# A fused four-layer graph network: the node and edge work of the first pass in another order on TensorE, ScalarE, VectorE and the store queue

## What was changed

The lists of stages in `first_pass` are put in another order; no arithmetic is added or taken away.

- TensorE: the mixed product (`mul_mix`) goes from third place to sixth, behind ranking, `mul_h1` and `turn_s`; the turn of the own rows (`turn_d`) goes from first place to behind it, and from PSUM bank 6 to bank 5.
- VectorE: `scale_x1` and `scale_y2` go from lag 2, in eighth and tenth place, to lag 3, in first and second place; `take_h1` goes from lag 3 to lag 2; the others change places.
- ScalarE: the same stages with the same lags in another order; the squares of the mixed product (`sp1`) come last.
- The store of h1 is asked for at lag 3 instead of 4.

```diff
 # SyncE
-("n", 4, store(k.tab[0], H1R, h1r, h1_out)), ("n", 4, store(k.tab[2], X2R, x2, x2_out)),
+("n", 3, store(k.tab[0], H1R, h1r, h1_out)), ("n", 4, store(k.tab[2], X2R, x2, x2_out)),

 # TensorE
 def mul_h1(g, h, b):                       # mul_h2 alike
-    clear(g, 1, (xdt, "e", 1, 1), (h2t, "n", 1, 0))
+    clear(g, 1, (h2t, "n", 1, 0))
 def turn_d(g, h, b):
     pe.wait_ge(own_arrived[b], (h + 1) * 32)
-    clear(g, 1, (h2t, "n", 1, 0), (xdt, "e", 1, 0))
-    turn_e(B[6], XD[b], d_turned)
+    clear(g, 1, (joined, "e", 2, 0), (xdt, "e", 1, 0))
+    turn_e(B[5], XD[b], d_turned)
 def mul_a(g, h, b):
-    clear(g, 2, (joined, "e", 2, 0))
+    clear(g, 2, (xdt, "e", 1, 1), (joined, "e", 2, 0))
-run(pe, ("e", 1, turn_d), ("n", 1, turn_x), ("n", 2, mul_mix), ("n", 2, turn_h1), ("e", 1, turn_s),
-    ("n", 1, mul_h1), ("e", 2, rank), ("n", 1, mul_h2), ("e", 1, mul_b), ("e", 2, mul_a))
+run(pe, ("n", 1, turn_x), ("n", 2, turn_h1), ("e", 2, rank), ("n", 1, mul_h1), ("e", 1, turn_s),
+    ("n", 2, mul_mix), ("e", 1, turn_d), ("n", 1, mul_h2), ("e", 1, mul_b), ("e", 2, mul_a))

 # ScalarE
-copy_d = on(XDT, B[6], d_turned, xdt, ACT.Copy, [b_mul])
-run(act, ("e", 4, relu_h), ("n", 4, spread(sp3, ...)), ("n", 2, relu_h2), ("n", 3, spread(sp2, ...)),
-    ("e", 1, copy_d), ("n", 1, copy_x), ("n", 2, spread(sp1, ...)), ("n", 1, relu_h1))
+copy_d = on(XDT, B[5], d_turned, xdt, ACT.Copy, [b_mul])
+run(act, ("n", 2, relu_h2), ("n", 1, copy_x), ("n", 4, spread(sp3, ...)), ("n", 1, relu_h1),
+    ("e", 4, relu_h), ("n", 3, spread(sp2, ...)), ("e", 1, copy_d), ("n", 2, spread(sp1, ...)))

 # VectorE
-run(dve, ("e", 3, join), ("n", 2, add_y), ("n", 3, take_h1), ("n", 3, scale_x2),
-    ("n", 4, scale_x3), ("n", 3, add_y3), ("e", 1, total), ("n", 2, scale_x1),
-    ("e", 2, match), ("n", 2, scale_y2), ("e", 1, add_bias))
+run(dve, ("n", 3, scale_x1), ("n", 3, scale_y2), ("n", 2, add_y), ("e", 3, join), ("n", 2, take_h1),
+    ("e", 1, total), ("n", 4, scale_x3), ("e", 2, match), ("n", 3, scale_x2), ("n", 3, add_y3),
+    ("e", 1, add_bias))
```

More of the change, by code:

```diff
@@ L1128, in _ @@
                 relu_h2 = on(H2T, B[6], h2_mul, h2t, ACT.Relu, [yt], bias=k.bl2_col[:, 0:1])
-                copy_d = on(XDT, B[6], d_turned, xdt, ACT.Copy, [b_mul])
[L1130 to L1134, removed]
+                copy_d = on(XDT, B[5], d_turned, xdt, ACT.Copy, [b_mul])
+                run(act, ("n", 2, relu_h2), ("n", 1, copy_x), ("n", 4, spread(sp3, y3, tile_of(Y3))),
+                    ("n", 1, relu_h1), ("e", 4, relu_h), ("n", 3, spread(sp2, y2, tile_of(Y2))), ("e", 1, copy_d),
+                    ("n", 2, spread(sp1, mixed, lambda b, j: B[2 + j // 2][:, (j % 2) * 2 * D:(j % 2) * 2 * D + D])))
             @block.vector
```

## What the kernel has to compute

```python
edge_index = jnp.stack([src, dst])
x = _layernorm(x + _L0_gnn_ref(x, edge_index, ...))              # SAGE, two layers
x = _layernorm(x + _L1_gnn_ref(x, ..., edge_index, edge_type_3)) # attention, 3 relations
x = _layernorm(x + _L2_gnn_ref(x, weight, bias, src, dst))       # GCN
x = _layernorm(x + _L3_gnn_ref(x, edge_attr_16, src, dst, ...))  # GIN

def _sage_conv(h, src, dst, Wl, bl, Wr, n_nodes):                # twice in _L0_gnn_ref
    msg = h[src]
    agg = jax.ops.segment_sum(msg, dst, num_segments=n_nodes)
    deg = jax.ops.segment_sum(jnp.ones((src.shape[0],), h.dtype), dst, num_segments=n_nodes)
    agg = agg / jnp.maximum(deg, 1.0)[:, None]
    return agg @ Wl + bl + h @ Wr
```

## Where the time went without the edit

| | before |
|---|---|
| median of three runs | 2921.2 us |
| the profiled execution, its time | 2917.82 us |
| the profiled execution, its span | 2916.1 us |
| TensorE busy over the span | 2312.1 us (79%) |
| VectorE busy over the span | 2037.4 us (70%) |
| ScalarE busy over the span | 1797.5 us (62%) |
| GpSimd busy over the span | 1749.2 us (60%) |
| VectorE busy from 400 to 700 us | 286.38 of 300 us |

### Its profile

One profiled execution on the slowest core, in us unless ns is written; L12 is line 12 of the kernel. 1 busy time (PEld: TensorE's weight loads), 2 busy tenths in 40 slices (PEclk: granted clock), 3 DMA queues, 4 the chain that ended last, 5 costly groups with the idle time before them and its releaser, 6 DMA issues. The chain is left out here.

```text
span 2916.1 us, 62630 instructions
## 1 busy us (share of the span) xinstructions
PE 2312.1 (79%) x12841; PEld 1726.7 (59%) x12927; DVE 2037.4 (70%) x5247; ACT 1797.5 (62%) x7028; POOL 1749.2 (60%) x1802
## 2 busy tenths in 40 slices
PE   1588888888887566499987879887888868887886
PEld 1266666666665566465555668886666645565554
DVE  6699999999999688779985625554887733333333
ACT  0378888888887466655545656675777733444443
POOL 1266666667674777577744412224666637777776
PEclk9599999999999898899999999998999978889898
DMA  1067777777776676555541237885666632222221
GB/s 34 21 212 238 240 240 241 241 241 239 239 239 225 168 203 193 167 138 141 148 110 59 73 115 223 228 227 165 196 203 202 205 77 71 68 72 67 69 71 53
DMA packets 586428, 463.77 MB, mean 159 GB/s; under 512 B 104785, under 2 KB 482760, under 8 KB 586330
## 3 DMA queue, kind: packets, MB, share of 16 engines
q1 hardware_dynamic: 541992, 375.11, 42.1%
q0 software_dynamic: 43904, 87.26, 11.5%
q10 hardware_dynamic: 462, 0.60, 0.1%
HBM read 233.76 MB, written 231.34 MB: 159 GB/s over the span
## 5 line engine op out<-in xcount | busy, mean ns | idle before, releaser
L962 POOL DMA_INDIRECT dn_XS<-x,dn_ends x196 | 195.2, 996 | 235.1 <-PE dn_bank L1062 146.9
L840 POOL DMA_INDIRECT gi_XS<-tab,gi_src_now x196 | 205.8, 1050 | 101.8 <-issue 58.3
L822 POOL DMA_INDIRECT gc_XS<-tab,gc_src_now x196 | 202.6, 1034 | 102.1 <-PE gc_bank L759 60.7
L962 POOL DMA_INDIRECT dn_XD<-x,dn_ends x196 | 222.7, 1136 | 59.8 <-issue 59.8
L2168 POOL DMA_INDIRECT out<-gi_OUT,gi_now x196 | 214.4, 1094 | 59.7 <-issue 56.4
L1041 PE MATMUL dn_bank<-pair_mix,dn_YT 128*128 128x256 f32 x784 | 194.1, 390 | 49.1 <-DVE dn_YT L1143 49.0
L877 ACT ACTIVATE dn_sp_square<-dn_Y 128x128 f32<-128x128 f32 x784 | 230.0, 296 | 1.6 <-DVE dn_Y L1164 1.3
L822 POOL DMA_INDIRECT ga_XS<-tab,ga_src_now x196 | 186.4, 951 | 65.1 <-issue 57.7
L822 POOL DMA_INDIRECT s_XS<-tab,s_src_now x196 | 191.2, 976 | 56.1 <-issue 43.4
L857 DVE TENSOR_TENSOR_SCAN gi_AG<-same,gi_AG,gi_MS 128x512 f32<-128x512 f32 (+1 forms) x48 | 61.7, 1285 | 201.7 <-ACT gi_MS L2265 201.7
L1041 PEld LDWEIGHTS dn_bank<-pair_mix,dn_YT 128*128 128x128 f32 x784 | 140.9, 189 | 86.1 <-issue 40.0
(11 more groups left out here) (426 smaller groups left out, 8009.2 us busy)
## 6 DMA issues: line engine op xcount, KB each, us to landing
dn_X<-x SPq DMA_DIRECT2D x98, 256.0 KB
tab<-dn_X1R SPq DMA_DIRECT2D x98, 256.0 KB, 3.3
tab<-dn_H1R SPq DMA_DIRECT2D x98, 256.0 KB, 3.4
tab<-dn_X2R SPq DMA_DIRECT2D x98, 256.0 KB, 3.8
tab<-dn_X3R SPq DMA_DIRECT2D x98, 256.0 KB, 3.9
x_own<-dn_XD SPq DMA_DIRECT2D x98, 128.0 KB
tab<-dn_HR SPq DMA_DIRECT2D x98, 128.0 KB
s_XD<-tab SPq DMA_DIRECT2D x49, 256.0 KB
```

The source lines that it names most:

```text
L822: pool.indirect_dma_start(self.bufs[b][:, j * T:(j + 1) * T], None, self.table, bass.IndirectOffsetOnAxis(ap=self.now[b][:, j:j + 1], axis ...
L840: pool.indirect_dma_start(self.bufs[b][:, j * T:(j + 1) * T], None, self.table, bass.IndirectOffsetOnAxis(ap=self.now[b][:, j:j + 1], axis ...
L962: pool.indirect_dma_start(buf[b][:, j * T:(j + 1) * T], None, x, bass.IndirectOffsetOnAxis(ap=ends[b][:, j, which:which + 1], axis=0)).the ...
```

## Forecast, written ahead of the run

The prediction took VectorE to bound the first pass, so only its idle time could be won. The scan's wait, 14 us, taken from 2921 gave 2907 us, range 2892 to 2927 us.

## Measured

The edit saved 0.79% of the run time.

The changed kernel took 2897.06 us, median of four runs (2893.36 to 2900.71), beside 2920.57 us for the kernel before on the same chip: a ratio of 0.9921, 95% interval 0.9909 to 0.9933, or 23.5 us less. The profiled execution had a span of 2891.6 us, 24.5 us shorter than before.

The account below looks back on a forecast made before the run.

Parts of the forecast that it names:

- VectorE sets the pace: First pass, 400 to 700 us: VectorE is busy 286.38 of 300 us, TensorE 262.71, ScalarE 246.33; VectorE's work stays as it is.
- Only its listed idle time can be won, at most 36 us: VectorE in the first pass: idle 13.6 us in 300, at most about 36 us over the pass's roughly 800 us.
- The scan's wait goes, worth 14 us: VectorE's idle time ahead of the segment scan, 7.1 us in 49 steps, goes: 14 us over 98 steps.
- The idle time ahead of the join is the loop's turn and stays: VectorE ahead of the join: 2.7 us idle, mostly the turn of the loop, expected to stay.
- The idle time ahead of x1, said to stay: VectorE ahead of x1: 4.2 us idle, mostly the hand-over from the reciprocal, expected to stay.
- The waits of the new order all have a few tenths of slack: Bias add behind own-row product, own-row copy behind x2 squares, x1 behind last squares: each a few tenths of a microsecond slack.

## Afterwards

### Why the time fell by 23.5 us where 14 were predicted

**The main cause.** In the kernel before, the mixed product of a group sat in a chain that held VectorE, the engine that sets the pace, at several places of the same step: it waits for VectorE's sum of h2 and x, and behind it came the turn of the source rows (for the scan), the ranking (for the match), the squares (for the reciprocal of x1) and, behind the squares and `mul_h1`, `relu_h1`, `mul_h2`, `mul_b` and `mul_a` (for the join). The new order puts the turn, `mul_h1` and the ranking ahead of the product, takes `relu_h1` from behind the squares, lets x1 and y2 come a step later, and puts the join behind them. The waits that went were worth 0.72 us in a pair of steps by the starts (scan 0.43, join 0.18, match 0.11), 32 us over the loop's 44 pairs; new costs within VectorE's list, below, took a good part back. Of the 24.5 us by which the two profiled executions differ, 18.1 were won in the loop and 7.6 ahead of it, and the drain took 2.0 more. The run that shows the cause left every place in the order as before and only halved the product's columns inside the loop, leaving out the half that y2 reads: the kernel took 2885.46 us, 32 us less, and VectorE no longer stood idle ahead of the scan, the match and the join. Some 6 us of the 32 come from x3, which GpSimd's compare no longer met. The same halving in the changed kernel gave no gain that could be measured (2894.24 us; a step in the loop 7.931 us beside 7.953).

**VectorE sets the pace: right. Only its listed idle time can be won, at most 36 us: the total stayed below that, but the listed idle time is no ceiling.** VectorE was busy 286.38 of 300 us and is busy 290.34 of 300 us now, which would be 11 us over 800 us; the loop alone got 18.1 us shorter. A wait also costs lost overlap (next step), and VectorE's work did not stay as it was: the order decides which of its instructions meet GpSimd's compare and run longer.

**The scan's wait goes, worth 14 us: right in kind, sized too small.** The listed idle time went from 7.1 us in 400 us to none. But VectorE starts an instruction 0.08 us before the one ahead of it ends when nothing holds it, and a wait loses that too. From the start of the instruction ahead of it to its own, the scan cost 0.90 and 0.74 us in the two steps of a pair, and 0.60 without a wait: 0.44 us a pair, 0.43 of which the change won, or 19 us over the loop's 44 pairs.

**The idle time ahead of the join is the loop's turn and stays: wrong.** It fell from 2.7 us to none, 0.18 us a pair by the starts, some 8 us. When the ranking was put ahead of `mul_h1` in the old order, the join waited 17.3 us in 400 us, which shows it as a place where the product chain can hold VectorE. The old 2.7 us needed both the chain and the loop's turn. They stand only in the step at the turn, 0.1 us each; there the join started 0.52 us behind the end of `mul_a`, as late as in the run with the ranking ahead (0.52 to 0.53), where it did wait. With the product halved in the old order the loop turned at the same place, the join started 0.83 us behind `mul_a`, and no idle time was left ahead of it. The idle time ahead of x1, said to stay, did stay (4.2 and 4.3 us).

**The waits of the new order all have a few tenths of slack: right for those that were named, incomplete.** The bias add, the copy of the own rows and x1 hold VectorE nowhere, with more room than a few tenths: the bias add starts 1.3 us behind the end of the product that it reads, and the reciprocal of x1 1.1 us behind the end of the square root on ScalarE that it reads. The copy of the own rows does wait, 53.9 us in 400, for their turn and not for the x2 squares, on ScalarE, where it costs nothing. Not seen were two costs within VectorE's own list: the y3 add stands right behind the scaling that writes its input, 0.37 us a pair more (16 us), and the sum of h2 and x now overlaps GpSimd's compare, 766 ns instead of 680, 0.17 us a pair (8 us). In turn x3 lost its own meeting with the compare (758 to 692 ns, 0.14 us a pair, 6 us) and the match came 0.11 us a pair sooner (5 us). That these four add up to 13 us lost is read from the traces; none was tried alone.

**The start of the pass: not in the sum.** The first scan in the loop starts 7.6 us sooner. Own rows turned first meant that TensorE's first product of the pass waited for a gather; x is turned at 133.68 us instead of 139.04. With the own rows first again in the first step alone, the pass ended 3.7 us later in the trace, which is below what the timed runs resolve (2896.98 us beside 2897.06). Another 0.6 us were won ahead of the pass; the remaining 3.3 us and the 2.0 us that the drain takes more were not tried. Both fit x1 and y2 a step later, as this leaves less to do in the first steps and more in the last.

So the forecast of 14 us less named the right chain and one of the places that it holds, and the rest of the 23.5 us is in terms that it sized too small or left out, gains and costs that partly cancel.

**Neither half of the order alone gave the gain.** The prediction took the wait of the scan for the gain and the later x1 for its company. With the turn of the source rows alone put forward, only behind the product instead of behind the turn of h1 as well, the scan's idle time was gone too, and the kernel took 2931.65 us, 12 us more than before: the wait moved to the reciprocal of x1 (8.8 us in 400 us instead of 0.1), and the compare fell on the sum. With the turn behind the product in the new order one run took 3116.3 us: the scan waited 1.4 us in one step of a pair and 2.9 us in the other, in which the product ran at the lower level of TensorE's clock (3.5 us in place of 2.0).

### What to carry to other kernels

Where one product feeds several stages of the engine that sets the pace, look at how far each stage is from waiting before moving one of them: the wait listed is the one that ended last, and the next may be 0.04 us behind it (in the kernel before, the reciprocal of x1 started 0.36 to 0.37 us behind the start of the square root that it reads, and 0.33 us is the shortest seen). To learn what a chain costs in all, shorten its longest member (here by halving a product's columns) in the old order and in the new one; the two differences say more than a swap, which opens one place and closes another. When a wait grows more than expected, look at the granted clock of that stretch before looking for another wait. When a tight engine is reordered, read start to start, and keep an instruction off the place right behind the one that writes its input.

### What was not expected of the hardware

- An instruction of VectorE with both inputs in SBUF and the compare of GpSimd slow each other. The sum of h2 and x (128 x 512 elements, two inputs in SBUF) took 0.68 us alone and 1.00 us where the compare started 0.6 us into it; the compare took 0.94 us beside a copy that reads PSUM, 1.19 us beside the end of the sum, and 1.35 us beside x2 and x3. The Trainium skill, page "SBUF — State Buffer", section "Who interferes with whom", says that a VectorE instruction with two SBUF inputs contends with a GpSimd instruction that reads SBUF, and one with at most one SBUF input, outside the two-port modes, does not. The trace agrees on who contends. The same page says in the section "SBUF: two separate sides" that the one that starts first gets the shared pair of ports for its whole instruction and the other blocks. By the recorded starts the trace does not always bear this out: the sum started 0.6 us ahead and still took 0.32 us longer, and the measurement decides. In the changed kernel it depends on the distance: where the compare starts together with the sum or up to 0.2 us behind it, the sum keeps its 0.68 us and the compare takes 1.3 to 1.5 us, as the page would have it; where it starts 0.4 to 0.6 us into the sum, the sum takes 0.8 to 1.0 us and the compare 1.2 us.
- Consecutive instructions of VectorE overlap by 0.08 us in the records, and an instruction that waits for the semaphore of the one just ahead, whose output it reads, costs 0.19 us more (x2 to y3 0.80 us from start to start instead of 0.61).
